# Causal attention with a gated expert layer on 8 cores: query order in half blocks, narrower value products, last heads projected with queries on partitions

### What does this kernel compute?

```python
xn = layernorm(x)                                   # x: (4, 1024, 128)
# attention, 16 heads of 64
q, k, v = (xn @ w_q, xn @ w_k, xn @ w_v), each reshaped to (bs, n, 16, 64); q and k divided by sqrt(8) each
att = softmax(where(causal, q k^T, -inf))
attn = (att @ v).reshape(bs, n, 1024) @ w_u + b_u
# experts, 8 of width 512, the 2 best of a softmax router per token
x2 = layernorm(xn) * gamma + beta
ffn = xn + sum over the chosen e of score_e * (relu(x2 @ W1_e + b1_e) @ W2_e + b2_e - c_e + c_total)
out = x + attn + ffn
```

### What was edited?

- The host lays out the tokens in half blocks: a block of 128 keys holds 64 own tokens and then 64 of the other core. The queries are the first halves of all eight blocks, so in the product with the values a key block needs 64 queries fewer than the block before it: the columns of the eight blocks go from 512, 512, 384, 384, 256, 256, 256, 256 to 512, 448, 384, 320, 256, 192, 128, 64. Blocks of zeros that padded the narrow products are no longer made.
- In the setup the second normalisation works on 64 partitions and eight blocks, and TensorE makes eight transposes instead of four.
- The last two heads are no longer split, and their projection has queries on partitions: o and w_u enter one plain fp32 product per query block. Head 14's product with the values comes one unit earlier, the last head's runs whole after the last transposes, and the accumulator is transposed in the midst of it. Its normalisation is the scalar of the last additions.

```diff
@@ -177,22 +177,22 @@
             if kind == "y":
                 return 2 * n + 2
             if kind == "out":
-                return 2 * n + 3 + int(n == PAIRS - 1)
+                return 2 * n + 3
             return 2 * NX + 1
 
         DIRECT = 4
         AHEAD = 3
         STEPS = 2 * QB
         WARM, WARM_BETWEEN, WARM_AGAIN = 20, 3, 2
-        MADE_FIRST, MADE = 6, 13
-        HALVES = (slice(2 * P, NQ), slice(0, 2 * P))
+        MADE_FIRST, MADE = 6, 7
+        HALVES = (slice(0, 2 * P), slice(2 * P, NQ))
 
         def aux_jobs(it, u):
 
             hidden, v = [("h", FB * it + f) for f in range(FB)], 4 + 2 * it
             if it == PAIRS - 1:
                 return [hidden[0:2], [("pv", 2 * it - 1)], hidden[2:4], [("y_first", it), ("out", it - 1)],
-                        [("y_second", it)], [("c_total", 0)], [("pv", 2 * it)], []][u]
+                        [("y_second", it)], [("pv", 2 * it)], [], [("c_total", 0)]][u]
             more_v = v < 4 * GROUPS
             more_qk = [("qk", 3 * (it + 2) + k) for k in range(3)] if it + 2 < PAIRS else [None] * 3
             jobs = [([] if it else [("qk", 5)]) + hidden[0:1],
...
@@ -397,12 +397,11 @@
                     load_gates(0)
                     load_gates(1)
             sp.wait_ge(t_ready, chunk_no(UNITS - QB + 1))
-            sp.dma_start(res[:, :, :], x_t[:, 0::2, :]).then_inc(ld_res, 16)
+            for i in range(2):
+                sp.dma_start(res[HD * i:HD * (i + 1), :, :], x_t[0:HD, i::2, :]).then_inc(ld_res, 16)
             out_t = out.rearrange("(t p) e -> p t e", p=P)
-            for i in range(2):
-                sp.wait_ge(f_done, i + 1)
-                blocks = slice(HALVES[i].start // P, HALVES[i].stop // P)
-                sp.dma_start(out_t[:, blocks, :], res[:, blocks, :]).then_inc(stored, 16)
+            sp.wait_ge(f_done, 2)
+            sp.dma_start(out_t[:, 0:2, :], res[:, 0:2, :]).then_inc(stored, 16)
             sp.wait_ge(stored, 32)
 
         @block.gpsimd
...
@@ -515,12 +513,6 @@
 
             for h in range(2):
                 nc.gpsimd.memset(q_zd[h][:, 0, :].bitcast(F32), 0.0).then_inc(made, 1)
-            for t in (*pT_hi, *pT_lo):
-                nc.gpsimd.memset(t[:, 2048:PT].rearrange("p (k q) -> p k q", q=256)[:, 2:4, 0:P].bitcast(F32), 0.0
-                                 ).then_inc(made, 1)
-            for t in (pT_hi[1], pT_lo[1]):
-                nc.gpsimd.memset(t[:, 0:2048].rearrange("p (k q) -> p k q", q=512)[:, 2:4, 0:P].bitcast(F32), 0.0
-                                 ).then_inc(made, 1)
             nc.gpsimd.memset(csum[:, :, :], 0.0).then_inc(made, 1)
             split_wqk(0)
             pool.wait_ge(var_done, 3)
...
@@ -700,11 +679,14 @@
                             hidden_hi(n)
                     if unit % QB == 3 and unit < UNITS - 1:
                         load_recip(unit // QB)
-                    if unit == UNITS - 2:
-                        load_last_recip()
-
+
+            act.wait_ge(o_ready, HEADS)
+            act.wait_ge(ct_ready, 1)
             for half in HALVES:
-                last_pair_hi(HEADS - 1, half)
+                nc.scalar.activation(o_last[:, half], ps[:, O_BANK, half], ACT.Copy).then_inc(o_copied, 1)
+            out_t = out.rearrange("(t p) e -> p t e", p=P)
+            act.wait_ge(f_done, QB)
+            nc.scalar.dma_start(out_t[:, 2:QB, :], res[:, 2:QB, :]).then_inc(stored, 16)
 
         @block.vector
         def _(dve):
...
@@ -747,8 +729,8 @@
             for t in range(QB, KB):
                 nc.vector.tensor_scalar(xn[:, t, :], xs[:, t, :], mv[:, t, 0:1], ln1[:, 2, t:t + 1],
                                         ALU.subtract, ALU.mult).then_inc(xn_done, 1)
-            step(nc.vector.tensor_tensor(ln2[:, 0, :], mv[:, 0::2, 1], ln1[:, 2, 0::2], ALU.mult))
-            step(nc.vector.tensor_tensor(ln2[:, 1, :], ln2[:, 0, :], ln1[:, 2, 0::2], ALU.mult))
+            step(nc.vector.tensor_tensor(ln2[:, 0, :], mv[0:HD, :, 1], ln1[0:HD, 2, :], ALU.mult))
+            step(nc.vector.tensor_tensor(ln2[:, 1, :], ln2[:, 0, :], ln1[0:HD, 2, :], ALU.mult))
             nc.vector.tensor_scalar(ln2[:, 2, :], ln2[:, 1, :], LN_EPS, None, ALU.add).then_inc(var_done, 1)
             for i in range(2):
                 dve.wait_ge(xT_hi, i + 1)
...
@@ -760,8 +742,9 @@
             step(nc.vector.reciprocal(ln2[:, 4, :], ln2[:, 3, :]))
             dve.wait_ge(xn_act, QB)
             dve.wait_ge(xn_done, QB)
-            for t in range(QB):
-                nc.vector.tensor_scalar(x2[:, t, :], xn[:, 2 * t, :], ln2[:, 4, t:t + 1], 1.0, ALU.mult, ALU.mult
+            for i in range(2):
+                t = slice(QB * i, QB * (i + 1))
+                nc.vector.tensor_tensor(x2[:, t, :], xn[0:HD, t, :], ln2[:, 4, t].unsqueeze(2).to_broadcast([HD, QB, P]), ALU.mult
                                         ).then_inc(x2_done, 1)
 
             def hidden_lo(n):
...
@@ -908,44 +886,37 @@
                         route_gates()
                     if it == 0 and u == 6:
 
-                        own_hi, own_lo = (t[:, :].rearrange("p (t q) -> p t q", q=P)[:, 0::2, :] for t in (xnT_hi, xnT_lo))
+                        own_hi, own_lo = (t[:, :].rearrange("p (t q) -> p t q", q=HD)[:, 0::2, :] for t in (xnT_hi, xnT_lo))
                         nc.vector.scalar_tensor_tensor(
-                            out=acc[:, :].rearrange("p (t q) -> p t q", q=P), in0=own_hi.bitcast(F32),
+                            out=acc[:, :].rearrange("p (t q) -> p t q", q=HD), in0=own_hi.bitcast(F32),
                             scalar=par[:, BU:BU + 1], in1=own_lo.bitcast(F32), op0=ALU.add, op1=ALU.add).then_inc(acc_step, 1)
                     for kind, n in late:
                         if kind == "h":
                             hidden_lo(n)
-                        if kind == "c_total":
-                            add_biases()
                     if u == (6 if it < PAIRS - 1 else 3) and it:
                         add_out(it - 1)
-                    if u == (5 if it < PAIRS - 1 else 7):
+                    if u == 5:
                         head_norm(2 * it)
-                    if u == 7 and it == PAIRS - 1:
-                        last_pair_lo(2 * it, slice(0, NQ))
                     for kind, n in aux_jobs(it, u):
                         if kind == "y_second":
                             add_expert(n)
 
-            for i, half in enumerate(HALVES):
-                dve.wait_ge(o_ready, HEADS + i)
-                if i == 0:
-                    dve.wait_ge(ld_r_last, 16)
-                    dve.wait_ge(o_lo, HEADS - 1)
-                nc.vector.tensor_tensor(o_n[:, half], ps[:, HALF_BANKS[i], half], r_last[:, half], ALU.mult).then_inc(o_norm, 1)
-            for half in HALVES:
-                last_pair_lo(HEADS - 1, half)
-            for i, half in enumerate(HALVES):
-                dve.wait_ge(out_ready, PAIRS + i)
-                dve.wait_ge(acc_step, acc_no("c", 0))
-                nc.vector.tensor_tensor(acc[:, half], ps[:, OUT_BANKS[i], half], acc[:, half], ALU.add).then_inc(acc_step, 1)
-
-            dve.wait_ge(ld_res, 16)
-            for i, half in enumerate(HALVES):
-                dve.wait_ge(f_ready, i + 1)
-                v = res[:, half.start // P:half.stop // P, :]
-                nc.vector.tensor_tensor(v, ps[:, F_BANKS[i], 0:2 * P].rearrange("p (t e) -> p t e", e=P), v, ALU.add
-                                        ).then_inc(f_done, 1)
+            add_biases()
+
+            rest = res.rearrange("p t e -> p (t e)")
+            dve.wait_ge(ld_res, 32)
+            dve.wait_ge(f14_ready, 1)
+            nc.vector.tensor_tensor(rest, ps[:, F14_BANK, :], rest, ALU.add).then_inc(rest_done, 1)
+            dve.wait_ge(accT_ready, 1)
+            dve.wait_ge(rest_done, 1)
+            nc.vector.tensor_tensor(rest, ps[:, ACC_BANK, :], rest, ALU.add).then_inc(rest_done, 1)
+            dve.wait_ge(rest_done, 2)
+            dve.wait_ge(rec_done, HEADS)
+            for t in range(QB):
+                dve.wait_ge(f15_ready, t // 2 + 1)
+                nc.vector.scalar_tensor_tensor(out=res[:, t, :], in0=ps[:, F15_BANKS[t // 2], P * t:P * (t + 1)],
+                                               scalar=rinv[:, (HEADS - 1) % 4, t:t + 1], in1=res[:, t, :],
+                                               op0=ALU.mult, op1=ALU.add).then_inc(f_done, 1)
 
         @block.tensor
         def _(pe):
...
@@ -967,12 +938,12 @@
                 bank_is_read("qk", n)
                 w = int(k != 1)
                 if k == 1:
-                    m_hi, m_lo = (t[:, :].rearrange("p (t q) -> p t q", q=P)[:, 0::2, :] for t in (xnT_hi, xnT_lo))
+                    m_hi, m_lo = (t[:, :].rearrange("p (t q) -> p t q", q=HD)[:, 0::2, :] for t in (xnT_hi, xnT_lo))
                 else:
                     m_hi, m_lo = (t[:, 256 * k:256 * k + 512] for t in (xnT_hi, xnT_lo))
                 dst = ps[:, ring_bank("qk", n), :]
```

(106 more changed lines are left out.)

### What does the profiler show before the change?

One profiled execution on the slowest core, in us unless ns is written; L12 is line 12 of the kernel. 1 busy time (PEld: TensorE's weight loads), 2 busy tenths in 40 slices (PEclk: granted clock), 3 DMA queues, 4 the chain that ended last, 5 costly groups with the idle time before them and its releaser, 6 DMA issues.

```text
span 230.3 us, 4117 instructions; the slowest of 8 cores (227.0 to 230.3 us)
## 1 busy us (share of the span) xinstructions
PE 215.6 (94%) x1250; PEld 182.7 (79%) x1250; DVE 185.0 (80%) x390; ACT 171.3 (74%) x361; POOL 173.5 (75%) x235
## 2 busy tenths in 40 slices
PE   7797889988999999999999999999999998999983
PEld 6595777867787898789888888789888887888882
DVE  2886899839896988788796988697896879898954
ACT  2585998747995889758985898678984897599521
POOL 8568697794878999798968999798969994638300
PEclk9999999999999999999999999999999999999999
DMA  5378074869359365864758284946565385840211
GB/s 142 91 174 172 0 148 106 166 102 245 109 99 162 107 130 149 160 127 100 188 132 187 50 160 115 186 138 119 145 138 126 84 189 112 180 123 3 91 46 46
DMA packets 17397, 29.05 MB, mean 126 GB/s; under 512 B 2300, under 2 KB 7136, under 8 KB 17376
## 3 DMA queue, kind: packets, MB, share of 16 engines
q1 hardware_dynamic: 14944, 24.57, 48.7%
q10 hardware_dynamic: 2432, 4.23, 7.3%
HBM read 14.32 MB, written 0.31 MB: 64 GB/s over the span
## 4 chain that ended last, share of the span: by engine, by line
PE 40%; DVE 17%; ACT 16%; issue 10%; DMA 7%; POOL 5%; SPq 2%; ACTq 1%; DVEq 0%; POOLq 0%
PE ps L1037 8%; PE ps L1004 8%; PE ps L1017 6%; PE ps L958 5%; DVE pT_lo L794 5%; DVE hid_lo L769 4%; PE ps L960 4%; PE ps L959 4%; ACT pT_hi L627 4%; ACT prb L616 4%; ACT h_st L592 3%; DVE prb L783 3%; ACT hid_hi L598 2%; SPq L349 2%; DMA k_c<-k_hi 2%
## 5 line engine op out<-in xcount | busy, mean ns | idle before, releaser
L783 DVE CUSTOM_DVE_ANT_0 prb<-ps,mask 128x1024 f32<-128x1024 f32 (+1 forms) x64 | 52.2, 817 | 20.0 <-PE ps L1004 19.5
L627 ACT ACTIVATE pT_hi<-ps 128x256 fp32r<-128x256 f32 (+1 forms) x96 | 47.7, 514 | 23.6 <-PE ps L1017 23.6
L616 ACT ACTIVATE prb<-prb,nmax 128x1024 f32<-128x1024 f32 (+1 forms) x64 | 53.0, 829 | 12.5 <-DVE nmax L783 11.3
L794 DVE TENSOR_TENSOR pT_lo<-ps,pT_hi 128x256 fp32r<-128x256 f32 (+1 forms) x96 | 54.4, 592 | 8.8 <-ACT pT_hi L627 7.7
L1017 PE MATMUL ps<-ident,prb 128*128 128x128 f32 x320 | 48.1, 273 | 1.2 <-DVE vv L775 1.1
L1017 PEld LDWEIGHTS ps<-ident,prb 128*128 128x128 f32 x320 | 38.2, 141 | 7.7 <-DVE vv L775 1.6
L1037 PE MATMUL ps<-pT_hi,vv 128*128 128x256 f32 (+2 forms) x120 | 38.0, 334 | 1.0 <-DVE g_bc L814 1.0
L1037 PE MATMUL ps<-pT_lo,vv 128*128 128x256 f32 (+2 forms) x120 | 36.2, 324 | 0.0
L1004 PE MATMUL ps<-k_hi,q_zd 128*128 128x256 f32 (+1 forms) x96 | 29.5, 361 | 1.6 <-issue 0.9
L1004 PE MATMUL ps<-k_c,q_zd 128*128 128x256 f32 (+1 forms) x96 | 29.0, 357 | 0.0
L769 DVE SCALAR_TENSOR_TENSOR hid_lo<-h_st,rb,hid_hi 128x512 fp32r<-128x512 f32 x32 | 29.0, 910 | 0.0
(11 more groups left out here) (149 smaller groups left out, 484.4 us busy)
## 6 DMA issues: line engine op xcount, KB each, us to landing
w_raw<-w SPq DMA_DIRECT2D x16, 256.0 KB, 4.5
q_zd<-q_hi SPq DMA_DIRECT2D x15, 256.0 KB, 3.3
k_c<-k_lo SPq DMA_DIRECT2D x15, 256.0 KB, 4.0
k_c<-k_hi SPq DMA_DIRECT2D x15, 256.0 KB, 4.5
r_bc<-recip_rows ACTq DMA_DIRECT2D x15, 256.0 KB, 3.8
g_bc<-gate_rows SPq DMA_DIRECT2D x9, 256.0 KB, 6.2
q_zd<-q_lo SPq DMA_DIRECT2D x16, 128.0 KB, 3.2
wqk_raw<-w_qk SPq DMA_DIRECT2D x8, 128.0 KB, 5.2
```

Source lines behind the costliest of these rows:

```text
L616: nc.scalar.activation(v, v, ACT.Exp, bias=nmax[:, m], scale=-1.0, accum_out=rsum[:, head % 4, slot:slot + 1]).then_inc(exp_done, 1)
L627: nc.scalar.activation(pT_view(pT_hi[head % 2], unit, c), chunk_view(unit, c), ACT.Copy).then_inc(t_hi, 1)
L783: nc.vector.tensor_tensor_reduce(prb[slot_of(unit)][:, :], score_view(unit), mask[:, NK - n:NK], 1.0, MASKED, ALU.add, ALU.min, nmax[:, m] ...
L794: nc.vector.tensor_tensor(pT_view(pT_lo[head % 2], unit, c), chunk_view(unit, c), pT_view(pT_hi[head % 2], unit, c).bitcast(F32), ALU.subt ...
```

### How long did it take before?

| | |
|---|---|
| time, median of 3 runs | 235.28 us (232.87 to 235.59) |
| the profiled execution: its time | 232.11 us |
| its span, slowest core (all cores 227.0 to 230.3) | 230.3 us |
| PE, matmul | 215.6 us busy, 94% |
| PE, weight load | 182.7 us, 79% |
| DVE | 185.0 us, 80% |
| ACT | 171.3 us, 74% |
| POOL | 173.5 us, 75% |
| granted TensorE clock | 0.998 to 1.000 on all but one core, 0.996 there |

### What was expected?

TensorE was taken to set the pace, busy 160.4 of 165 us. Narrower products 1.7 plus the end 2.0 minus the start 0.3 gave 3.4 us saved, from 235.3 to 232.0 us, range 229.0 to 240.0.

### Did it help?

Change in run time: -1.1%.

The changed kernel takes 231.02 us (median of 6 runs, 228.89 to 233.58), the one before 233.01 us (median of 6 runs, 232.67 to 235.59). The ratio is 0.9891, 95% interval 0.9841 to 0.9940: about 2.5 us faster, between 1.4 and 3.7 us. The two medians lie only 2.0 us apart, because they are over all runs, two slow ones of the changed kernel among them, while the ratio compares fast runs alone. (In the cut reference above, q and k are each divided by 8, the root of 64; "sqrt(8)" there is a slip on which nothing rests.)

What follows compares the result with a forecast made beforehand.

Steps and rivals of the forecast that it cites:

- The term of the end: Behind the last transposes, a copy, small fp32 products and scaled additions replace normalisations, splits and output products: net 2.0 us saved.
- head 14's product moving one unit earlier: At the end, this 2.58 us product moves ahead of two units' transposes, into time in which TensorE partly waits.
- The other half of the step: At the end, the last head's whole product waits for the last transposed chunk: about 2.6 us instead of 1.3.
- The step on narrow products: Products with the values in every head: no shorter step below 256 columns; 1.7 us saved for 16 heads.
- The 64 columns less in the second and the fourth block: In each head's product with the values, only these cuts count: 4 x 64 columns, 0.11 us a head.
- The step that failed: Over the heads, TensorE, busy 160.4 of 165 us, sets the pace, so 0.11 us a head counts as saved.
- The rival with narrow products at a lower rate: 192- and 128-column products take 0.23 us, not 0.12: 7 us more, ending at 239.5 us; slower by over 2%: 0.28.
- The start: the term: In the setup, eight transposes in place of four, which took 0.44 us: 0.3 us lost.

Runs made afterwards that it cites:

- its nearest relative: The changed kernel with the six blocks of zeros written again in the setup: 229.13 us, ratio 0.9842 to the kernel before the change.

### Why was the prediction right in its total and which steps missed?

I had forecast 3.4 us saved as the sum of 1.7 us from narrower products, 2.0 us at the end and 0.3 us lost at the start, and so 232.0 us. Measured were 231.02 us and a saving of 2.5 us (ratio 0.9891, interval 0.9841 to 0.9940). That the time came so close is in part luck. I had counted from 235.3 us, the median of three runs of the kernel before; over six runs it is 233.0 us. From there my saving would have given 229.6 us. The start too high by 2.3 us and the saving too high by 0.9 us partly cancel.

**The main cause is the shorter end.** From the last expert's gate product (VectorE's first row for it, the mark from which I count) to the end of the core the kernel took 14.99 us before and 13.04 us after, the same on all eight cores within 0.1 us. With the new end and all products as wide as before it took 13.47 us; with the narrow products and the old end, 14.81 us. So 1.5 to 1.8 us of the 2.0 come from the end's new form. They lie behind the last head's product with the values: before, VectorE still had the split of head 14, the last but one, to finish, then came the last head's normalisation, two splits, the output products, the addition, four transposes and the last addition, 4.79 us from the start of the last product; after, a copy, eight records of plain fp32 products and four scaled additions, 2.72 us. Only one of these pieces was measured alone: with the accumulator's transposes and their addition put back behind the projection, the end grew by 0.33 us, the two additions less the transposes that no longer stood ahead. How the rest divides is open.

**The term of the end was somewhat too large, and its reasoning in part wrong.** I had put 2.0 us on it beside 1.7 us for the narrower products of all sixteen heads; of the 2.0 us measured at the end, 0.2 to 0.4 us come from the narrower products, so the term itself is 1.5 to 1.8 us. I had also counted on head 14's product moving one unit earlier into idle time of TensorE. With this move alone undone the end took 12.89 us instead of 13.04: the move is worth nothing, or costs 0.15 us. With or without it the last transposes start 3.26 us behind the mark, against 4.87 us before. What had held them up was other work of TensorE that the change also takes away or moves: eight one-column products, 0.8 us, which now come later, a wait for reciprocals of some 0.5 us and their transposing, 0.1 us; head 14's product is narrower by 0.2 us. The rows show these parts, but no run takes them apart. The other half of the step was right in kind: the last head's whole product behind its last split takes back what the earlier split gives. The last split ends 6.5 us behind the mark before and 5.2 us after, while the last product starts at 7.7 and 8.0 us.

**The step on narrow products was right on the floor and too large in what is kept.** I had read from a row of one-column products (0.12 us apiece) that a product below 256 columns costs as much as one of 256. The trace after shows it: weight loads 0.11 us apart through 192, 128 and 64 columns. Widening just these three back to 256 columns cost 0.27 us in the stretch from the second to the eighth gate product, which holds eleven heads' products with the values: 0.02 us a head, where time by columns would have cost 0.33 us a head. The total of that kernel rose by more, 2.5 us against its nearest relative, and only 0.6 us of that is found in the parts that are steady from core to core; the rest is unexplained. The Trainium skill, "TensorE: Matmul & The Clock Gate", section "LDWEIGHTS (loading the stationary operand)", gives the time of a weight load as its columns over 1.2 in ns, from which I estimate 107 ns for 128; the step of 0.11 us in the trace agrees. Its section "Back-to-back issue gap" says that the step of a stream is set by both the load and the product; for 512 columns it names about 131 ns, and here it is 0.23 us, so for these products the measurement stands.

The 64 columns less in the second and the fourth block were to give 0.11 us a head. The stretch with eleven heads became 0.77 us shorter (139.85 to 139.08), 0.07 us a head, for all the narrowing together; with all blocks wide again it was at 139.86 us. TensorE itself passes one head's product and the first score product behind it 0.15 us or more sooner on core 0. But once an iteration it then waits, at a projection of q and k, for VectorE to split a transposed chunk, and there the gain of the iteration's first head is lost: in the iteration of heads 10 and 11 this projection starts 6.31 us behind the first head's product before and 6.30 us after, with TensorE idle ahead of it for 0.23 us after, and in none of the five iterations that have such a wait on core 0 does it start more than 0.06 us sooner. Over that core the waits grow from 1.3 to 1.8 us. The gain of the second head is kept, which makes 0.14 us an iteration. The step that failed was to count a full TensorE (160.4 of 165 us busy) as one in which each saved 0.1 us is kept: a row of 256 columns lasts 0.28 us at a step of 0.12, so waits of up to 0.16 us behind it count as busy, and VectorE sets the pace once an iteration. The fourteen heads ahead of the end at 0.07 us each make an estimate of 1.0 us, to which 0.4 us come at the end, where nothing waits: 1.4 us in place of 1.7.

**The rival with narrow products at a lower rate did not come true.** It would have added 7 us, which on 232 us makes 239, not the 239.5 that I wrote. The five kernels with all products narrow had the stretch with eleven heads in 138.95 to 139.09 us, the two with wider ones in 139.35 and 139.86 us.

**The start: the term was right, but it is partly swallowed.** Eight transposes instead of four cost 0.38 us on every core (0.97 instead of 0.59 us from the last projection product to the first product of the values). Yet the first scores started at 17.66 us, not later than 18.13: on five of eight cores before the change they waited for a transfer, and started 0.09 us after it had landed, so that work ahead of that wait is free there. Which cores wait changes between executions, also between kernels with the same setup, and is a part of the 2 us and more over which a core's first scores scatter.

**From the stretches to the measured time.** The medians of the stretches give 0.5 + 0.8 + 2.0 us saved and 0.4 us lost in the early stretch, 2.8 us; the medians of the spans, 229.0 and 226.5 us, give 2.6 us. The early part, from the first scores to the second gate product, lies between 54.6 and 61.2 us over cores and kernels, and since the slowest core counts, its share of the result is not settled. So the sum that remains for the change proper is 2.7 us in the two steady parts.

### What carries over to other kernels?

Price a narrower product by its weight load first: with 128 columns of weights, going below 256 columns bought 0.02 us a head here in the body of the kernel, and the 64 columns less in the two wider blocks some 0.05 us. Then ask which engine sets the pace at each wait of the loop: here VectorE took back the gain of every second head, although TensorE looked full. At the end of a kernel count what stands behind the last product, operation by operation: normalising after the projection, as the scalar of an addition that has to be made anyway, together with a projection that puts queries on partitions, took the reciprocal broadcast, two splits and the accumulator's transposes out of the path and gave most of the gain. Undo a move alone before crediting it; here the one that looked best in the chain of waits was worth nothing.

### What did the runs show of the hardware?

Weight loads in fp32r (128 columns of weights) keep a step of 0.11 us under products of 192, 128 and 64 columns. The matmul rows of the profile show steps of 0.08 us for narrow products, but the next wide product is late by the difference (0.21 instead of 0.12 us), so one reads the rate from the weight loads. In the midst of a kernel, TensorE's granted clock fell to half (1.2 GHz) for 3.4 us on one core of the changed kernel, 0.2 us behind the end of an idle time of 1.80 us. That core ended 3.6 us behind the next slowest of the same run, but the wait and what caused it are in these 3.6 us as well as the clock. An idle time does not always bring such a fall: on a core of the kernel with narrow products and the old end TensorE stood idle for 2.62 us and kept its clock.
